# Weight casts moved, second-norm half rows ahead, deeper output rings in an eight-core transformer layer

### What is the reference?

```python
def layernorm(x): return (x - mean(x)) / sqrt(var(x) + 1e-5)
def rms(t, gamma): return t * rsqrt(mean(t * t) + 1e-8) * gamma
# x: (4, 4096, 2048) f32; 16 query heads, 4 key/value heads, head size 128
h = layernorm(x)
q, k, v = rms(h @ Wq, q_gamma), rms(h @ Wk, k_gamma), h @ Wv
attn = softmax(causal(q @ k.T * 128 ** -0.5)) @ v          # k, v shared by 4 heads
x = x + (attn @ Wo + h)
h = layernorm(x)
g = silu((h @ fp8(gate_w)) * gate_scale)                    # 2048 x 6144
u = (h @ fp8(up_w)) * up_scale
x = x + ((g * u) @ fp8(down_w)) * down_scale                # 6144 x 2048
```

### What does the change do?

Wq is no longer cast into DRAM: each slot's 1 MB tile is cast from f32 straight into its SBUF buffer by GpSimd's queue, in all four chunks. The casts of Wo are spread: one late in the opening, three in slots 2, 5 and 8. The last Wo tile of a chunk is requested in slot 5 of it rather than 6. In the fourth chunk a half row stands between the two query groups, and in the gate stage a half row is loaded and normalised one unit ahead. Some tables of the filler order differ, and the rings of the last stage hold 8 and 6 tiles for 4 and 4.

```diff
@@ tables
-            if k == 2 and n < NSLOT - 1:
+            if k == (4 if n > 8 and n % 8 >= 6 else 2) and n < NSLOT - 1:
                 items.append(("q", 0))
...
-        pre, post = [], []
-        if qc == 2:
-            post = [("l", hp, 0)]
         if qc == 3 and 1 <= hp <= 4:
-            pre, post = [("l", 8 + 2 * hp - 2, 0)], [("l", 8 + 2 * hp - 1, 0)]
-        groups = pre + (w + q if hp == 6 else q + w) + post
+            groups = [q[0], ("l", 6 + 2 * hp, 0)] + q[1:] + w + [("l", 7 + 2 * hp, 0)]
+        else:
+            groups = (w + q if hp in (5, 6) else q + w) + ([("l", hp, 0)] if qc == 2 else [])
...
-                cost.append(0.24 + 2 * w / 960 + (1.3 if k == LAG and n > 0 else 0.0))
+                cost.append(0.24 + 2 * w / 960 + (2.0 if k == LAG and n > 0 else 0.0))
...
-            t.append(round(total * acc / sum(cost)))
+            t.append(round(total * min(1.0, acc / (sum(cost) * (0.75 if qc == 0 else 1.0)))))
...
-            ends.append(min(i for i, x in enumerate(t) if x >= done))
+            e = min(i for i, x in enumerate(t) if x >= done)
+            if n < NSLOT - 1 and fill[n][len(ends)][0] == "q":
+                e = max(e, stream[n].index(("q", 0)) + 1)
+            ends.append(e)
@@ SBUF rings
-        x1o = [sb(f"x1o{i}", [128, 512], F32, 192 + 2 * i) for i in range(4)]
-        outt = [sb(f"outt{i}", [128, 512], F32, kb) for i, kb in enumerate((188, 190, 200, 202))]
+        x1o = [sb(f"x1o{i}", [128, 512], F32, kb) for i, kb in enumerate((192, 194, 196, 198, 164, 166, 172, 174))]
+        outt = [sb(f"outt{i}", [128, 512], F32, kb) for i, kb in enumerate((188, 190, 200, 202, 184, 186))]
@@ sync (DMA queue)
-                load_wq(0)
-                load_wq(1)
-                load_wq(2)
...
-                    if n + 3 < NSLOT:
-                        load_wq(n + 3)
+                    halves = [g[1] for g in FILL[n] if g[0] == "l"]
+                    if len(halves) > 1:
+                        load_x1l(halves[0])
...
-                    if qc and hp % 2 == 0:
+                    if qc and hp in (0, 2, 4):
                         load_wo(qc - 1, hp // 2)
...
+                    if qc and hp == 5:
+                        load_wo(qc - 1, 3)
...
                         lc = RIDE[icg]
-                        store_ts(lc)
                         if lc + 1 < 32:
                             load_x1l(lc + 1)
+                        store_ts(lc)
@@ gpsimd
-                for j in range(8):
-                    eng.wait_ge(s_nrm, 6 + 2 * j)
-                    eng.dma_start(out=wqb[j], in_=wq[j]).then_inc(d_wqb[j], 16)
-                for j in range(4):
-                    eng.wait_ge(s_nrm, 23 + 3 * j)
+                def load_wq(n):
+                    if n >= 2:
+                        eng.wait_ge(s_f, FIDX["q", n - 2, 1] + 1)
+                    eng.dma_start(out=wq_sb[n % 2][:, :, :], in_=wq[n % 8]).then_inc(d_wq[n % 2], 16)
+                def cast_wo(j):
                     eng.dma_start(out=wob[j], in_=wo[j]).then_inc(d_wob[j], 16)
+                eng.wait_ge(s_nrm, 16)
+                load_wq(0)
+                eng.wait_ge(s_nrm, 20)
+                load_wq(1)
+                eng.wait_ge(s_nrm, 24)
+                cast_wo(0)
+                load_wq(2)
...
+                    if n + 3 < NSLOT:
+                        load_wq(n + 3)
+                    if n in (2, 5, 8):
+                        cast_wo(1 + (n - 2) // 3)
...
-                        if len(ls) > 1 and idx == 0:
+                        if len(ls) > 1 and idx == 2:
                             norm2(ls[0])
-                        if ls and idx == last - 9:
+                        if ls and idx == last // 2 + 1:
                             norm2(ls[-1])
...
-                        if icg in RIDE:
-                            norm2(RIDE[icg])
+                        if icg + 1 in RIDE:
+                            norm2(RIDE[icg + 1])
@@ vector
-                        todo.setdefault(min(e + 1, last), []).append(j)
+                        todo.setdefault(e, []).append(j)
```

More of the change, by code:

```diff
@@ L156, in _build @@
     out = nc.dram_tensor("out", [TOK, D], F32, kind="ExternalOutput").ap()
-    wqb = scratch("wqb", [8, 128, DC * 256], BF16)
     wob = scratch("wob", [4, 128, 16 * 512], BF16)
@@ L170, in _build @@
         d_xs = [sem(f"d_xs_{i}") for i in range(4)]
-        d_wqb = [sem(f"d_wqb_{i}") for i in range(8)]
         d_wob = [sem(f"d_wob_{i}") for i in range(4)]
@@ L184, in _build @@
         d_dw = [sem(f"d_dw_{i}") for i in range(4)]
-        d_x1o = [sem(f"d_x1o_{i}") for i in range(4)]
-        d_out = [sem(f"d_out_{i}") for i in range(4)]
+        d_x1o = [sem(f"d_x1o_{i}") for i in range(8)]
+        d_out = [sem(f"d_out_{i}") for i in range(6)]
         s_pre, s_bn, s_rs1, s_nm, s_nrm = sem("s_pre"), sem("s_bn"), sem("s_rs1"), sem("s_nm"), sem("s_nrm")
@@ L363, in store_ts @@
                     eng.dma_start(out=xn2d[j, :, hh * 1024:(hh + 1) * 1024], in_=tst[:, :]).then_inc(d_ts, 16)
[L365 to L370, removed]
                 def load_wo(c, fch):
@@ L414, in _ @@
                         load_xp(w)
-                    halves = [g[1] for g in FILL[n] if g[0] == "l"]
-                    if halves:
+                    if len(halves) == 1:
                         load_x1l(halves[0])
+                    if qc and hp == 5:
+                        load_wo(qc - 1, 3)
                     if len(halves) > 1:
@@ L455, in load_x1o @@
                     hf, fch, tt = m // 32, m % 32 // 8, TORD[m % 8]
-                    if m >= 4:
-                        eng.wait_ge(s_o, m - 3)
-                    eng.dma_start(out=x1o[m % 4][:, :], in_=x1d[8 * hf + tt, fch]).then_inc(d_x1o[m % 4], 16)
+                    if m >= 8:
+                        eng.wait_ge(s_o, m - 7)
+                    eng.dma_start(out=x1o[m % 8][:, :], in_=x1d[8 * hf + tt, fch]).then_inc(d_x1o[m % 8], 16)
                 eng.wait_ge(s_xnp, 32)
@@ L462, in _ @@
                     eng.wait_ge(d_x1s[b], 16 * 32)
-                for m in range(4):
+                eng.wait_ge(s_uv, NU0)
+                for m in range(8):
                     load_x1o(m)
@@ L468, in _ @@
                     eng.dma_start(out=out[(8 * hf + tt) * 128:(8 * hf + tt + 1) * 128, fch * 512:(fch + 1) * 512],
[L469 to L473, removed]
+                                  in_=outt[m % 6][:, :]).then_inc(d_out[m % 6], 16)
+                    if m + 8 < 64:
+                        load_x1o(m + 8)
+                for b in range(6):
+                    eng.wait_ge(d_out[b], 16 * ((63 - b) // 6 + 1))
             @blk.gpsimd
@@ L1027, in down_out @@
                         eng.wait_ge(s_do, m + 1)
-                        eng.wait_ge(d_x1o[m % 4], 16 * (m // 4 + 1))
-                        if m >= 4:
-                            eng.wait_ge(d_out[m % 4], 16 * (m // 4))
+                        eng.wait_ge(d_x1o[m % 8], 16 * (m // 8 + 1))
+                        if m >= 6:
+                            eng.wait_ge(d_out[m % 6], 16 * (m // 6))
                         else:
                             eng.wait_ge(d_ts, 16 * 32)
-                        eng.tensor_tensor(outt[m % 4][:, :], dtmp[m % 2][:, :], x1o[m % 4][:, :], ALU.add).then_inc(s_o, 1)
+                        eng.tensor_tensor(outt[m % 6][:, :], dtmp[m % 2][:, :], x1o[m % 8][:, :], ALU.add).then_inc(s_o, 1)
                 evict("q", 0, 0, 0)
@@ L1055, in _ @@
                     qc, hp = divmod(n, 8)
-                    last = len(STREAM[n]) - 1
                     todo = {}
                     for j, e in enumerate(GEND[n]):
-                        todo.setdefault(min(e + 1, last), []).append(j)
+                        todo.setdefault(e, []).append(j)
                     if hp == 0 and qc >= 2:
```

### What did one profiled run look like?

One profiled execution on the slowest core, in us unless ns is written; L12 is line 12 of the kernel. 1 busy time (PEld: TensorE's weight loads), 2 busy tenths in 40 slices (PEclk: granted clock), 3 DMA queues, 4 the chain that ended last, 5 costly groups with the idle time before them and its releaser, 6 DMA issues.

```text
span 3629.8 us, 44302 instructions; the slowest of 8 cores (3585.6 to 3629.8 us)
## 1 busy us (share of the span) xinstructions
PE 3293.4 (91%) x15874; PEld 1514.5 (42%) x15874; DVE 1065.9 (29%) x1515; ACT 1080.5 (30%) x1072; POOL 442.3 (12%) x611
## 2 busy tenths in 40 slices
PE   4896879999896878878889999999899999999999
PEld 2443334444443333333334444444344444444444
DVE  4552446567675556321110000011100000000111
ACT  3442568788786778200000000000000000000000
POOL 0000223222212122211110000000000000000000
PEclk9998989999998999989999999999999999999999
DMA  8894223333322123654443435466543444452564
GB/s 193 198 196 111 70 102 103 128 118 123 119 94 90 53 67 105 133 140 71 69 58 36 41 36 52 84 99 85 97 54 36 41 38 39 40 54 24 82 94 92
DMA packets 102498, 314.45 MB, mean 87 GB/s; under 512 B 11280, under 2 KB 11408, under 8 KB 90768
## 3 DMA queue, kind: packets, MB, share of 16 engines
q0 software_dynamic: 35696, 96.58, 27.8%
q1 hardware_dynamic: 66592, 215.04, 17.6%
HBM read 510.90 MB, written 65.01 MB: 159 GB/s over the span
## 4 chain that ended last, share of the span: by engine, by line
PE 79%; DMA 8%; ACT 4%; DVE 3%; issue 3%; POOL 2%; SPq 0%; DVEq 0%; ACTq 0%; POOLq 0%
PE pair L786 19%; PE pair L800 18%; PE pair L829 18%; PE pair L646 5%; DMA xrow<-xr 5%; PE pair L692 5%; PE pair L713 5%; PE pair L658 4%; ACT pbuf L1193 3%; PE pair L606 2%; PE pair L596 1%; POOL pbuf L543 1%; DMA xp<-xr 1%; PE pair L700 1%; DMA x1o<-x1d 1%
## 5 line engine op out<-in xcount | busy, mean ns | idle before, releaser
L1193 ACT ACTIVATE pbuf<-pair,bias,rall 128x1024 bf16<-128x1024 f32 (+3 forms) x640 | 678.8, 1078 | 213.7 <-PE pair L692 187.9
L786 PE MATMUL pair<-xn,gbuf 128*128 128x512 bf16 x3072 | 698.8, 387 | 0.0
L800 PE MATMUL pair<-xn,ubuf 128*128 128x512 bf16 x3072 | 678.7, 379 | 0.0
L829 PE MATMUL pair<-dbuf,fuse 128*128 128x512 fp8e4 x3072 | 667.6, 381 | 9.8 <-DVE dtmp L1026 9.8
L1217 ACT ACTIVATE gact<-pair,gus_sb 128x1024 bf16<-128x1024 f32 x96 | 107.2, 1116 | 1672.3 <-PE pair L786 1672.3
L1091 DVE SCALAR_TENSOR_TENSOR fuse<-pair,gus_sb,gact 128x1024 bf16<-128x1024 f32 x96 | 123.2, 1284 | 1219.2 <-PE pair L800 1219.2
L786 PEld LDWEIGHTS pair<-xn,gbuf 128*128 128x128 fp8e4 x3072 | 305.0, 100 | 373.9 <-issue 26.9
L829 PEld LDWEIGHTS pair<-dbuf,fuse 128*128 128x128 bf16 x3072 | 301.2, 98 | 375.8 <-issue 15.8
L800 PEld LDWEIGHTS pair<-xn,ubuf 128*128 128x128 fp8e4 x3072 | 300.7, 98 | 362.4
L713 PE MATMUL pair<-pbuf,vtok 128*128 128x512 bf16 (+3 forms) x1280 | 343.4, 351 | 23.2 <-ACT avc L1175 18.1
L692 PE MATMUL pair<-qhat,khat 128*128 128x512 bf16 (+3 forms) x1280 | 347.1, 353 | 6.7 <-ACT pbuf L1193 5.8
(11 more groups left out here) (104 smaller groups left out, 1889.3 us busy)
## 6 DMA issues: line engine op xcount, KB each, us to landing
xrow<-xr SPq DMA_DIRECT2D x32, 1024.0 KB, 16.1
wq_sb<-wqb SPq DMA_DIRECT2D x32, 1024.0 KB, 4.9
wo_sb<-wob SPq DMA_DIRECT2D x16, 2048.0 KB, 8.8
gbuf<-gw POOLq DMA_DIRECT2D x96, 256.0 KB, 5.3
ubuf<-uw POOLq DMA_DIRECT2D x96, 256.0 KB, 7.4
dbuf<-dw POOLq DMA_DIRECT2D x48, 512.0 KB, 9.3
xp<-xr SPq DMA_DIRECT2D x64, 256.0 KB, 5.0
x1d<-x1p SPq DMA_DIRECT2D x64, 256.0 KB, 4.9
```

The costliest lines, as they stand in the source:

```text
L786: last = eng.matmul(bank(b0 + th), gbuf[m % 4].bitcast(FP8)[:, dc * 128:(dc + 1) * 128], xn2[:, 4 * th:4 * th + 4, dc, :], start=dc == 0, ...
L800: last = eng.matmul(bank(b0 + 2 + th), ubuf[m % 4].bitcast(FP8)[:, dc * 128:(dc + 1) * 128], xn2[:, 4 * th:4 * th + 4, dc, :], start=dc == ...
L829: last = eng.matmul(bank(tt), fuse[:, 8 * icb + j, tt * 128:(tt + 1) * 128], dbuf[q % 4].bitcast(FP8)[:, j * 512:(j + 1) * 512], start=icb ...
L1193: eng.activation(out=pbuf[:, r % NP, :, off:512], in_=pair[sg % 2][:, :, off:512], func=AF.Exp, bias=bias[:, kvh:kvh + 1], scale=rall[:, k ...
```

### How fast was the old version?

| quantity | value |
|---|---|
| measured times | 3868.92, 3819.32, 3628.87 us (median 3819.32) |
| profiled execution | 3631.38 us; span of its slowest core 3629.8 us |
| TensorE busy | 3293.4 us (91%), granted clock 0.965 on that core |
| VectorE / ScalarE / GpSimd busy | 1065.9 / 1080.5 / 442.3 us |
| opening | about 0 to 365 us |
| first, second, third, fourth chunk | until about 485, 770, 1050, 1460 us |
| feed-forward block | from about 1468 us |
| Wq tile reloaded as bf16, 1024 KB | x32, median 4.9 us to landing |

### What happened to the run time?

Change in run time: -5.3%.

The changed kernel took 3438.33 us (median of 5 runs), the kernel before 3634.84 us beside it (5 runs too). The ratio is 0.9467, with a 95% interval of 0.9454 to 0.9481, so it is 5.3% faster. Single executions of either kernel were disturbed, up to 3976.89 and 3868.92 us; they are left out of the ratio and of all that follows, and the mean times without them are 3436.7 and 3629.9 us, 193 us apart.

The account below looks back on a forecast made before the run. TensorE was taken to bound the kernel, so gains come from its idle time. From the profiled 3631, 45 + 65 + 45 + 20 + 20 + 8 + 5 - 20 = 188 less gave about 3443; predicted 3440 us, range 3370 to 3640.

Parts of the forecast that it names:

- The price of the casts: Wq cast in every slot: charge of 20 us, for first-chunk slots and where a Wo cast shares the queue.
- the filler order: Order of the filler work: the other order was to give perhaps 5 us.
- the deeper rings: Rings of the output stage, where TensorE waited 9.8 us: deeper ones were to give 8 us.
- the opening: Opening, with most Wq and Wo casts taken out: 45 of 93.8 us of waits for normalised rows were to come back.
- 65 us for the wait: Gate and up stage: half rows normalised one unit ahead were to end almost all of the 67.0 us wait.
- 20 us for the clock: Gate and up stage and fourth chunk together: with the gaps gone, 20 us from a granted clock above 0.92.
- Its two premises: Wq casts in the slots: landing nearer 18.5 us than 4.9 us, and first-chunk slots of about 15 us.
- The fourth chunk's half rows: Fourth chunk: with the half requested ahead of the query work, 45 of the 56.1 us wait was to go.
- Wo requested a slot earlier: Last Wo tile asked for a slot earlier: 20 us of TensorE's 23.1 us wait on Wo tiles.

### Why the prediction came out right in total, and where its steps were off

The forecast was 3440 us and the measured time 3438.33 us. That they lie so close is luck: two terms were wrong by tens of microseconds, and they cancel. The price of the casts was 34 us too low; the filler order gave 20 us more than forecast, the deeper rings and the opening some 6 us more each.

**The main cause was as predicted.** Nearly half of the 193 us comes from the gate and up stage, where GpSimd now normalises a half row one unit ahead and TensorE no longer waits. With that part alone undone the kernel took 3528.47 us, 90 us more (85 us by the ratios to the kernel before), and the stage lasted 817.6 us as before the change, against 729.2. The forecast had 65 us for the wait and 20 us for the clock, there and in the fourth chunk together. Measured were 65.7 us of idle time and 22.7 us of busy time in that stage alone: 727.9 us for 3459 matmuls at a granted clock of 1.00, against 750.6 us at 0.96. TensorE sat idle for up to 10.5 us sixteen times before; behind the first of these gaps one set of 32 matmuls took 8.9 us, and 7.1 us without a gap. The Trainium skill ("TensorE: Matmul & The Clock Gate", "What's actually happening") says that the throttled state is the default one and that activity releases it. The traces agree in so far as the slower matmuls went with the gaps and came back with them.

**The casts: the gain of the opening was sized right and its price was not.** The step said that 45 us come back in the opening and that the casts in the slots cost 20 us, 25 us net. The opening did shrink by 51.3 us, and the casts did it, as the step said: with all of them put back where they were, and all else as changed, it lasted 358.9 us again, and TensorE waited there 87.5 us for normalised rows against 48.2 us. But that kernel as a whole took 3432 to 3446 us beside 3438. By the ratios to the kernel before it is 7 us slower than the changed one, with an interval from 10 us faster to 24 us slower, so the runs resolve no gain from moving the casts. By the stages of that kernel they save 49.4 us in the opening and cost 31.0, 7.5, 4.7 and 10.5 us in the four chunks, 53.7 us in all. The step that failed is the charge of 20 us. It asked whether a Wq tile would be late, and that cost 7.7 us, once. Its two premises were off as well: a Wq tile landed in 10.7 us (median), nearer the 4.9 us of the plain load than the 18.5 us it named, and a slot of the first chunk lasted about 20 us (138.6 us from the finish of its first to that of its eighth), not 15. It missed that a cast delays the plain loads beside it: the rows of the second chunk landed in 31.5 us rather than 8.2 beside a Wo cast and a Wq cast, and residual pieces in 6.8 us rather than 3.9 behind a Wq cast, each with work of TensorE waiting. With the Wo casts alone in the slots the wait for those rows was 16.3 us, with the Wq casts alone 12.5, with both 30.5 and with neither 7.2 (the openings of these kernels differ in length too); the waits for half rows in the fourth chunk were 24.9 us with Wq cast in each slot and 12.3 us with Wq through DRAM. The Trainium skill ("DMA: Bandwidth & Descriptors", "Queues, rings and completion order") says that each DMA engine takes turns between the queue rows it has work for, packet by packet. That fits a plain load on the sync queue slowed by a cast on GpSimd's, but no run here shows the turns themselves.

**The filler order was worth far more than the 5 us it was given.** With all casts put back (opening 358.9 us, 360.8 before the change), the time from the finish of the first to that of the eighth slot was 113.7 us with the new tables and 138.6 us with the old ones, 24.9 us less. The waits of TensorE for the squared queries, 22.6 us there before, are gone. The trace of before has that wait, and the forecast passed it over. Which of the table edits did it (query work packed into the first three quarters of a slot, or VectorE's copy one step earlier) was not tried.

**The fourth chunk's half rows.** The step gave back 45 of 56.1 us. The wait fell to 23.6 us, so 32.5 us came back, and the chunk is 33.8 us shorter. With all casts put back the wait is 13.0 us, 43.1 less than before, and the chunk 44.3 us shorter than before (354.7 against 399.0): the idea was sized rightly, and the casts of the same change took 10.5 us of it.

**Wo requested a slot earlier, and the rings.** For Wo 20 us were forecast; its wait fell from 23.1 to 3.3 us; no run had this edit alone undone. For the rings 8 us were forecast; with four tiles in each ring again the kernel took 3453.20 us, and from the first down matmul to its end it lasted 1344.8 us against 1330.5. The forecast counted the wait and little of the slower matmuls behind it: the whole end of the kernel is 14.3 us longer for 9.8 us of waits.

The parts as measured, by stages of the slowest core: 88 us from the gate stage, 14 from the rings, 93 from the four chunks with the casts held as before (27.3, 7.8, 13.7 and 44.3 us, which hold the filler order, the half rows and the earlier Wo), 2 from the opening with the casts held, and 4 us lost by the casts. These are the 193 us of the two spans split up, so that they add up proves nothing by itself. How the 93 us divide between those three was read from the waits and not tried one by one.

### What carries over to other kernels?

A transfer moved out of a DMA-bound stage isn't gained until the stage that takes it has been checked: look there for what loads beside it, and for what in-order work stands behind those loads, not only for the moved tile itself. Moving it on again may move the wait only, as with the Wo casts, where of 23 us saved in one chunk 21 were lost in the next. A producer one unit ahead, at no cost but an index and the order of two lines, was the best part here, and the short gaps of TensorE cost about a third more than themselves in slower matmuls behind them (22.7 us beside 65.7).

### What was not expected of the hardware?

The f32 casts have a wide reach. A 2048 KB Wo cast landed in 28.2 us in the first chunk, and 512 KB plain loads issued 8 us behind one took 31.5 us, nearly four times the 8.2 us they took with all casts in the opening. A 1024 KB Wq tile cast from f32 took 10.7 us (median of 32), its plain bf16 reload 4.9 us.

The end of the first chunk came out alike, at 496.7, 497.7 and 498.8 us, with openings of 309.5, 336.7 and 334.6 us. These are the changed kernel, the one with the Wo casts back in the opening and the one with Wq through DRAM. With all casts in the opening the chunk ended only at 515.1 us, and with two Wo casts moved behind it already at 473.4 us. The waits explain most of the agreement: rows and Wq tile together are waited for 38.2, 13.6 and 16.3 us there, so nearly all that an opening saved, its chunk lost.
